# A transformer tower on one core: its front with Wv stored turned, one fp32 table and row statistics from the table

**Profile.** The page is one execution under the profiler, slowest core; times in us unless marked ns, Lnnn a source line. Parts: engine busy times, 40 slices in busy tenths (PEclk is TensorE's granted clock), DMA queues, the critical chain, the costliest instruction groups (busy, mean ns, idle before and its releaser), DMA issues.

```text
span 284.7 us, 5772 instructions
## 1 busy us (share of the span) xinstructions
PE 230.2 (81%) x1924; PEld 218.1 (77%) x1924; DVE 189.9 (67%) x590; ACT 129.1 (45%) x250; POOL 141.2 (50%) x181
## 2 busy tenths in 40 slices
PE   2638999899884033999999999999999999992291
PEld 1538957799873022899999999999999999991291
DVE  4558499999988999948525345566666655551580
ACT  3635386687850200042222356675766666650020
POOL 1193340176672022468877767766767776342000
PEclk9999999999995555599999999999999999997577
DMA  7833890590204991088124111111111211001948
GB/s 231 222 65 86 230 264 18 153 398 24 61 2 115 361 365 38 23 322 324 40 78 142 50 50 48 53 52 51 50 51 52 61 50 52 29 21 43 299 136 233
DMA packets 21832, 35.17 MB, mean 124 GB/s; under 512 B 6625, under 2 KB 14602, under 8 KB 21451
## 3 DMA queue, kind: packets, MB, share of 16 engines
q1 hardware_dynamic: 18482, 27.04, 30.8%
q0 software_dynamic: 3072, 6.69, 7.9%
q10 hardware_dynamic: 248, 1.07, 1.0%
HBM read 26.00 MB, written 8.79 MB: 122 GB/s over the span
## 4 chain that ended last, share of the span: by engine, by line
PE 67%; DVE 20%; DMA 5%; issue 3%; ACT 1%; POOL 1%; SPq 1%; POOLq 0%; DVEq 0%; ACTq 0%
PE ps L1006 15%; PE ps L1012 15%; PE ps L1027 15%; PE ps L1060 4%; PE ps L905 3%; DMA projb<-in_proj_b_dram 3%; DVE region_a L1325 2%; DVE region_a L1172 2%; PE ps L810 2%; PE ps L992 2%; DMA wall<-yk_dram 2%; PE ps L985 2%; PE ps L926 1%; PE ps L791 1%; DVE xslo L1157 1%
## 5 line engine op out<-in xcount | busy, mean ns | idle before, releaser
L570 POOL DMA_INDIRECT yk_dram<-yg,to x48 | 50.0, 1043 | 30.5 <-DVE yg L1449 26.5
L1434 DVE TENSOR_TENSOR hT<-sil,ps 128x512 f32<-128x512 f32 x48 | 33.0, 688 | 38.4 <-ACT sil L720 21.6
L564 POOL DMA_INDIRECT xg<-x2tab_dram,idx x48 | 48.2, 1004 | 18.7 <-issue 14.3
L713 ACT ACTIVATE xTb<-ps 128x128 f32<-128x128 f32 x48 | 13.3, 278 | 65.8 <-PE ps L992 65.7
L727 ACT ACTIVATE w_up<-wall 128x1024 f32 x32 | 33.9, 1058 | 12.4 <-issue 12.4
L1027 PE MATMUL ps<-w_down,hT 128*128 128x128 f32 x256 | 33.9, 275 | 0.0
L1006 PE MATMUL ps<-xTb,w_up 128*128 128x128 f32 x256 | 33.8, 275 | 0.0
L1012 PE MATMUL ps<-xTb,w_up 128*128 128x128 f32 x256 | 33.8, 275 | 0.0
L720 ACT ACTIVATE sil<-ps 128x512 f32<-128x512 f32 x48 | 28.1, 585 | 10.7 <-PE ps L1006 10.7
L1027 PEld LDWEIGHTS ps<-w_down,hT 128*128 128x128 f32 x256 | 31.2, 192 | 0.2 <-issue 0.2
L1012 PEld LDWEIGHTS ps<-xTb,w_up 128*128 128x128 f32 x256 | 31.2, 192 | 0.0
(11 more groups left out here) (214 smaller groups left out, 467.6 us busy)
## 6 DMA issues: line engine op xcount, KB each, us to landing
wall<-in_wexp_dram SPq DMA_DIRECT2D x16, 768.0 KB, 8.3
wall<-yk_dram SPq DMA_DIRECT2D x4, 672.0 KB, 7.9
yk_dram<-blank SPq DMA_DIRECT2D x8, 280.0 KB
out_dram<-region_b SPq DMA_DIRECT2D x8, 256.0 KB, 3.4
ids_wide<-in_ids_dram SPq DMA_DIRECT2D x1, 1792.0 KB, 12.1
wv<-in_wv_dram ACTq DMA_DIRECT2D x1, 1024.0 KB, 7.4
region_b<-in_pick_dram SPq DMA_DIRECT2D x1, 896.0 KB, 7.1
xg<-x2tab_dram,idx POOLq DMA_INDIRECT x48, 2.6
```

Of the source, the lines that this page charges most:

```text
L564: pool.indirect_dma_start(xg[:, b % NG8, :], None, x2tab, bass.IndirectOffsetOnAxis(idx[:, b:b + 1], 0))\
L570: pool.indirect_dma_start(yk_dram, bass.IndirectOffsetOnAxis(to[:, b:b + 1], 0), yg[:, b % 4, :], None)\
L1434: dve.tensor_tensor(hT[:, b % 2, :], sil[:, b % 2, :], ps[:, 2 + b % 2, :], ALU.mult).then_inc(s["gate_done"], 1)
```

**Old kernel.**

| what | value |
|---|---|
| time, median of 3 (lowest to highest) | 285.52 us (284.78 to 286.79) |
| the profiled execution, its time and span | 286.63 us, 284.7 us |
| TensorE (PE) busy | 230.2 us (81%) |
| VectorE (DVE) busy | 189.9 us (67%) |
| ScalarE (ACT) busy | 129.1 us (45%) |
| GpSimd (POOL) busy | 141.2 us (50%) |
| chain that ended last, by engine | PE 67%, DVE 20%, DMA 5%, issue 3% |

**Reference program.**

```python
h = concatenate([emb_table[ids], feats @ proj_w + proj_b])   # feats: |rfft(window * frames of one-hot ids)|, per frame
x = (h - mean(h)) / sqrt(var(h) + 1e-5)
Q1, Q2, K1, K2 = split(x @ Wqkv + bqkv, 4)
attn = softmax(Q1 K1^T * scale) - lam * softmax(Q2 K2^T * scale)
out = (attn @ (x @ Wv + bv)) @ Wo + bo                       # Wv: 128 x 2048, Wo: 2048 x 128
h = h + out
```

**Change tried.** Wv is stored turned by the host, with bv as one more column, so that eight chunks are multiplied by Wo ahead of the encoder and eight behind the rows, and the result is turned once at the end. The table is used whole in fp32; mean and variance are formed for each table row (for the embedding part and the encoded part), spread to the 1056 rows by small products, and put together there. Squares, sums and roots go in three pieces of 352 columns. Twelve small loads become one packed tensor, and one normalization in four goes to ScalarE. TensorE gets 24 products of ones and 4 more of the spectrum whose results nothing reads.

```diff
+EARLY_CHUNKS = 8
+STAT_AT = 256
+WARM_ONES, WARM_SPECTRUM = 24, 4
...
-        select = front("select", [112, C], F32R)[:, :]
-        table_hi, table_lo = (front(f"table_{n}", [112, D], F32R)[:, :] for n in ("hi", "lo"))
...
             sp.dma_start(frame_ids[:, :], d["frame_ids"]).then_inc(s["ids_in"], 16)
             sp.dma_start(kc[:, 0:K_EARLY], d["kc"][:, 0:K_EARLY]).then_inc(s["early_in"], 16)
+            sp.dma_start(projw[:, :, :], d["proj_w"].rearrange("(k v) o -> k v o", v=V)).then_inc(s["proj_in"], 16)
+            n = EARLY_CHUNKS
+            sp.dma_start(wo[:, 0:n, :], d["wo"][:, 0:n, :]).then_inc(s["wv_in"], 16)
+            sp.dma_start(wvx[:, 0:n, :], d["wvx"][:, 0:n, :]).then_inc(s["wv_in"], 16)
+            sp.dma_start(table[:, :], d["table0"]).then_inc(s["emb_in"], 16)
+            sp.dma_start(small[:, :], d["small"]).then_inc(s["small_in"], 16)
             sp.dma_start(kc[:, K_EARLY:K_ALL], d["kc"][:, K_EARLY:K_ALL]).then_inc(s["sel_in"], 16)
-            sp.dma_start(projw[:, :, :], d["proj_w"].rearrange("(k v) o -> k v o", v=V)).then_inc(s["proj_in"], 16)
-            sp.dma_start(projb[:, :], d["proj_b"].partition_broadcast(BF)).then_inc(s["projb_in"], 16)
-            sp.wait_ge(s["table_clear"], 1)
-            sp.dma_start(table[96:96 + V, 0:DE], d["emb"]).then_inc(s["emb_in"], 16)
-            sp.dma_start(wo[:, :, :], d["wo"].rearrange("(c p) n -> p c n", p=128)).then_inc(s["wo_in"], 16)
...
+            sp.dma_start(wo[:, n:VC, :], d["wo"][:, n:VC, :]).then_inc(s["wv2_in"], 16)
+            sp.dma_start(wvx[:, n:VC, :], d["wvx"][:, n:VC, :]).then_inc(s["wv2_in"], 16)
+            sp.dma_start(wqkv[:, :, :, :].rearrange("k m a n -> k (m a n)"), d["wqkv"]).then_inc(s["wqkv_in"], 16)
...
-            pool.memset(table[:, :], 0.0).then_inc(s["table_clear"], 1)
             pool.memset(ones[:, :], 1.0).then_inc(s["ones_set"], 1)
-            pool.wait_ge(s["early_in"], 16)
-            pool.tensor_copy(dft[:, :], kc[:, K_DFT:K_DFT + IM + NK]).then_inc(s["dft_ready"], 1)
             pool.memset(eps[:, :], EPS).then_inc(s["eps_set"], 1)
...
+            pool.memset(part[:, :], 0.0).then_inc(s["table_clear"], 1)
             pool.memset(minus_half[:, :], -0.5).then_inc(s["half_set"], 1)
-            pool.wait_ge(s["sel_in"], 16)
-            pool.tensor_copy(select, kc[0:112, K_SEL:K_ALL]).then_inc(s["select_ready"], 1)
-            pool.wait_ge(s["wo_in"], 16)
-            pool.wait_ge(s["bvT_saved"], 1)
-            pool.wait_ge(s["mag_done"], 1)
-            pool.tensor_tensor(bvw[:, :, :], wo[:, :, :], bvT[:, :].unsqueeze(2).to_broadcast([128, VC, D]),
-                               ALU.mult).then_inc(s["pool_own"], 1)
-            n, made = VC // 2, 1
-            while n:
-                pool.wait_ge(s["pool_own"], made)
-                pool.tensor_tensor(bvw[:, 0:n, :], bvw[:, 0:n, :], bvw[:, n:2 * n, :], ALU.add).then_inc(s["pool_own"], 1)
-                n, made = n // 2, made + 1
...
             act.dma_start(span_ids[:, :], d["span_ids"]).then_inc(s["spans_in"], 16)
-            act.dma_start(bvr[:, :], d["bv"].rearrange("(c p) -> c p", p=128)).then_inc(s["bv_in"], 16)
-            act.dma_start(wv[:, :], d["wv"]).then_inc(s["wv_in"], 16)
             act.wait_ge(s["eps_set"], 1)
             act.activation(std1[:, 0:1], eps[:, :], ACT.Sqrt).then_inc(s["act_own"], 1)
 
 
-            act.wait_ge(s["spec_done"], 1)
-            for m in range(2):
-                act.activation(sq[:, m, :].rearrange("k (n c) -> k n c", n=N3),
-                               ps[m * IM:m * IM + NK, 0:N3, 0:NC3], ACT.Square).then_inc(s["sq_done"], 1)
-            act.wait_ge(s["power_ready"], 1)
-            act.activation(mag[:, :], power[:, :], ACT.Sqrt).then_inc(s["mag_done"], 1)
+            for n in range(N3):
+                of = slice(n * NC3, (n + 1) * NC3)
+                act.wait_ge(s["spec_done"], n + 1)
+                for m in range(2):
+                    act.activation(sq[:, m, of], ps[m * IM:m * IM + NK, n, 0:NC3], ACT.Square).then_inc(s["sq_done"], 1)
+            for n in range(N3):
+                of = slice(n * NC3, (n + 1) * NC3)
+                act.wait_ge(s["power_ready"], n + 1)
+                act.activation(mag[:, of], power[:, of], ACT.Sqrt).then_inc(s["mag_done"], 1)
...
-            def save_wvT(g):
-                act.wait_ge(s["wvT_done"], g + 1)
-                act.activation(wvT[:, 4 * g:4 * g + 4, :], ps[:, WVT_BANKS[g], :].rearrange("p (t n) -> p t n", t=4),
-                               ACT.Copy).then_inc(s["wvT_saved"], 1)
-            save_wvT(0)
-            save_wvT(1)
-            for g in range(3):
+            def normalize_fourth(g):
+                t = 4 * g + 3
+                act.wait_ge(s["rstd1_ready"], 1)
+                act.wait_ge(s["hrow_saved"], g + 1)
+                act.activation(xrow[:, t, :], hrow[:, t, :], ACT.Identity, bias=less1[:, t:t + 1],
+                               scale=rstd1[:, t:t + 1]).then_inc(s["xrow_act"], 1)
+            def save_h(g):
                 act.wait_ge(s["hrow_done"], g + 1)
                 act.activation(hrow[:, 4 * g:4 * g + 4, :], ps[0:RT, g, :].rearrange("p (t n) -> p t n", t=4),
                                ACT.Copy).then_inc(s["hrow_saved"], 1)
-            act.wait_ge(s["act_own"], 2)
-            for g in range(3):
-                if g:
-                    save_wvT(1 + g)
-                act.wait_ge(s["var1_ready"], g + 1)
-                act.activation(std1[:, 4 * g:4 * g + 4], mv1[:, 4 * g:4 * g + 4, 1], ACT.Sqrt,
-                               bias=eps[:, 0:1]).then_inc(s["std1_ready"], 1)
-            for n in range(N3):
+            def save_xT(n):
                 act.wait_ge(s["xT_done"], n + 1)
                 act.activation(xT[:, n * NC3:(n + 1) * NC3], ps[:, 3 + n, 0:NC3], ACT.Copy).then_inc(s["xT_saved"], 1)
 
-            act.wait_ge(s["bqk_in"], 32)
+            save_h(0)
+            act.wait_ge(s["act_own"], 2)
+            act.wait_ge(s["var1_ready"], 1)
+            act.activation(std1[:, :], var1[:, :], ACT.Sqrt, bias=eps[:, 0:1]).then_inc(s["std1_ready"], 1)
+            save_h(1)
+            normalize_fourth(0)
+            save_h(2)
+            normalize_fourth(1)
+            save_xT(0)
+            normalize_fourth(2)
+            save_xT(1)
+            save_xT(2)
+            act.wait_ge(s["wvo_done"], 1)
+            act.activation(wvoT[:, :], ps[:, 7, 0:D + 1], ACT.Copy).then_inc(s["wvoT_saved"], 1)
...
+            pe.wait_ge(s["ones_set"], 1)
+            for i in range(WARM_ONES):
+                mm(ps[0:RT, 6, 0:RT], ones[:, :], ones[:, :], start=True, stop=True)
             pe.wait_ge(s["dft_ready"], 1)
-            pe.wait_ge(s["ohf_ready"], 1)
             for n in range(N3):
-                last = mm(ps[0:IM + NK, n, 0:NC3], dft[:, :], oh_frame[:, n * NC3:(n + 1) * NC3], start=True, stop=True)
-            last.then_inc(s["spec_done"], 1)
+                pe.wait_ge(s["ohf_ready"], n + 1)
+                mm(ps[0:IM + NK, n, 0:NC3], dft[:, :], oh_frame[:, n * NC3:(n + 1) * NC3], start=True, stop=True).then_inc(s["spec_done"], 1)
+            for i in range(WARM_SPECTRUM):
+                mm(ps[0:IM + NK, 6, 0:NC3], dft[:, :], oh_frame[:, 0:NC3], start=True, stop=True)
 
             pe.wait_ge(s["ohs_ready"], 1)
-            pe.wait_ge(s["ones_set"], 1)
             for n in range(N3):
                 last = mm(ps[0:RT, 3 + n, 0:NC3], ones[:, :], oh_span[:, n * NC3:(n + 1) * NC3],
                           start=True, stop=True)
             last.then_inc(s["cnt_done"], 1)
 
-            pe.wait_ge(s["sel_in"], 16)
-            pe.wait_ge(s["bv_in"], 16)
-            pe.transpose(ps[:, 6, 0:VC], bvr[:, :], eye[0:VC, 0:VC]).then_inc(s["bvT_done"], 1)
-            def turn_wv(g):
-                if g == 1:
-                    pe.wait_ge(s["bvT_saved"], 1)
-                if g >= 2:
-                    pe.wait_ge(s["wvT_saved"], g - 1)
-                for c in range(4 * g, 4 * g + 4):
-                    last = pe.transpose(ps[:, WVT_BANKS[g], (c % 4) * 128:(c % 4 + 1) * 128],
-                                        wv[:, c * 128:(c + 1) * 128], eye)
-                last.then_inc(s["wvT_done"], 1)
-            pe.wait_ge(s["wv_in"], 16)
-            turn_wv(0)
-            turn_wv(1)
+            def wv_times_wo(chunks):
+                for c in chunks:
+                    last = mm(ps[:, 7, 0:D + 1], wo[:, c, :], wvx[:, c, :], start=(c == 0), stop=(c == VC - 1), skip_group_check=True)
+                return last
+            pe.wait_ge(s["wv_in"], 32)
+            wv_times_wo(range(EARLY_CHUNKS))
 
             pe.wait_ge(s["proj_in"], 16)
-            pe.wait_ge(s["mag_done"], 1)
+            pe.wait_ge(s["mag_done"], N3)
             by_id = mag[:, :].rearrange("k (f v) -> k v f", v=V)
             for v in range(V):
-                last = mm(ps[0:BF, 0, 0:DS], by_id[:, v, :], projw[:, v, :], start=(v == 0), stop=(v == V - 1))
```

(174 more changed lines are left out.)

69 lines of the change are left out of this document (32 added, 37 removed).

**Outcome.** The kernel now needs 1.0% less time.

The changed kernel took 282.05 us (median of 15 runs, 281.04 to 284.23) against 285.29 us before (282.77 to 286.79): a ratio of 0.9896, 95% interval 0.9869 to 0.9923. The forecast was 273.0 us. The profiled execution took 281.59 us with a span of 279.7 us.

What follows compares the result with a forecast made beforehand. The first 34 us were taken as one dependent chain whose savings carry to the end: 2.7 + 1.2 + 3.7 + 6.1 - 0.6 = 13.1 us, with 0.6 us allowed for new waits. Predicted 273.0 us, between 268.5 and 278.0.

Steps and rivals of the forecast that it cites:

- the term for the table: Behind the encoder: high and low parts of the table go, a small add and statistics of 39 columns remain; 3.7 us gained.
- the adding up of the front: First 34 us, a single dependent chain to the first projection: 2.7 + 1.2 + 3.7 + 6.1 - 0.6 = 13.1 us saved.
- the front's gain does reach the end: Behind the first 34 us: the program is the same and TensorE work dominates, so the saving should carry to the end.
- let the encoder start near 9.3 us: Ahead of the encoder: squares, sums and roots overlap by thirds, start near 9.3 us instead of 12.0; 2.7 us gained.
- a wait of VectorE of 2.7 us: Behind the squares' end at 8.15 us: VectorE stood 2.7 us behind the turned bv; that detour goes.
- everything from the table to the first projection: Statistics by matmul, rows from one fp32 table, 16 product instructions: 7.7 us instead of 13.8, so 6.1 us gained.
- two copies: Ahead of the first maxima: two copies of about 0.3 us move in front, 0.6 us lost.
- The price of the encoder: Encoder: unread matmuls and early Wv times Wo products ahead of it; 2.6 us instead of 3.84, 1.2 us gained.
- The rival in the forecast: Early Wv and Wo half lands near 14 us, holds the encoder, TensorE stays slow: 289 us; slower given 0.02.

Runs made afterwards that it cites:

- the fill: The changed kernel with 17 unread matmuls on all 128 rows and columns (7, 5, 5) in place of its 28 unread ones: 280.71 us, ratio 0.9847.

**Why the prediction was wrong.**

The direction was right, and so was the term for the table; the sum was not: 273.0 us was forecast, 282.05 us came. The step that failed is the adding up of the front. The forecast counted waits that the change removes (13.1 us) and took it that the work put in their place costs little or runs at TensorE's fast price. Up to the first maxima of the softmax, where the front ends, 5.2 us were gained (41.95 to 36.72 us) in the profiled executions, which differ by 5.0 us as a whole. So the front's gain does reach the end, as the forecast assumed. Of the missing 7.9 us, 3.2 lie ahead of the encoder, 2.7 between table and first projection, 1.2 in the encoder, 0.7 behind the first projection and 0.1 in the table.

**What made the kernel faster is one part, the fp32 table.** Before, the table was split on VectorE into a high and a low part, 1.53 and 2.46 us, while TensorE had nothing to do. With only this taken out of the kernel before, it took 279.66 us against 285.75 us (ratio 0.98, interval 0.9758 to 0.9841). The forecast gave this term 3.7 us, and in the changed kernel the stretch from the end of the encoder until TensorE can use the table did shrink from 4.27 to 0.67 us. Alone it is worth more than its own length, as TensorE then also reached the fast price earlier: its clock first rose at 20.6 us instead of 31.7, and the first sixteen instructions of Wv times Wo took 2.02 us instead of 3.75.

**All else in the change together made it slower.** The whole change came to a ratio of 0.9896 (0.9869 to 0.9923), its table part alone to 0.98: the rest took back some 2.4 us of median. It does save 16 transposes of Wv, but puts work in front of what it saves:

- The early products. The forecast let the encoder start near 9.3 us, since the roots would be ready; they were, at 9.03 us. (It read the gain off a wait of VectorE of 2.7 us, most of which lay ahead of the end of the squares at 8.15 us: that wait ended at 8.82 us.) But it counted the products of Wv and Wo ahead of the encoder only as something that wakes TensorE, and not as 3.81 us in TensorE's list, begun at 8.69 us when Wv had landed. The chain reached the encoder at 12.50 us: 2.7 us were counted, 0.5 us were lost. The failure lies deeper than the order: with these products moved behind the rows the encoder started at 8.96 us, and the first projection came at 27.28 us instead of 27.41. TensorE was busy for 19.2 of the 20 us from 10 to 30 us, where it had been busy for 13.9 before: its own work, at the price it runs at, is the bound of the front, and the forecast added up waits that were removed where it should have added up TensorE's list.
- Statistics by matmul. The forecast gave 7.7 us to everything from the table to the first projection; the statistics (3.65 us) and the rows (4.22 us) alone took 7.9, and the stage took 10.4. With statistics and all normalization on VectorE as before, first projection and first maxima came 1.2 us earlier and the kernel took 280.59 us.
- First projection to first maxima. The forecast charged 0.6 us for two copies; the stage grew by 1.3 us, from 8.0 to 9.3. The copies take 0.4 us of the chain. With ScalarE's first high parts ahead of the saving of the third turned part and of Wv times Wo, the stage took 8.4 us. In the kernel's time this could not be told apart (281.48 us).

What is left between the table part alone and the whole change lies behind the front: in the profiled executions the first maxima are 1.1 us apart and the first product of an expert 1.9 us. Ahead of it stand 24 instructions that both kernels have from the one before and whose results nothing reads. They took 5.37 us in the changed kernel and 4.42 us with the table part alone, and the granted clock rose from 0.50 to 1.00 at 115.9 us in the one and at 112.8 us in the other.

**The price of the encoder was taken too low.** The forecast leaned on the fast price that the products had met later in the kernel before. That the rate matters in the front is shown: with 17 unread matmuls on the whole array the products ahead of the encoder took 1.87 us instead of 3.81, and the kernel 280.71 us; the 28 small ones of the change did not bring it (without them the kernel took 282.59 us). But the encoder was counted at 2.6 us and took 3.80 us, and 3.76 us with the clock high as well. Its price comes from its stationary operand, every sixteenth number of a row: with the 66 numbers as neighbours it took 2.05 us, and with both edits the kernel took 277.5 us (ratio 0.9706, interval 0.9652 to 0.9759). So the time forecast for the encoder can be had, but not with this layout.

The rival in the forecast, an early half of Wv that lands near 14 us, did not occur: it landed at 8.65 us.

The rows took 4.2 to 5.3 us in the kernels with statistics by matmul, and this goes with the clock: in the changed kernel the clock rose at 23.8 us, during the rows, while without the 28 unread matmuls it rose at 13.5 us, fell again at 16.9 us and left the rows wholly at the low level. What no run settles: why the clock takes the one course or the other, how much of the 2.4 us each part takes in the time and not only at the first maxima, and what the stored turn of Wv, the packed loads and the pieces of squares and roots are worth by themselves, as none of them was run alone.

**What to carry to other kernels.**

When a change removes the waits of an engine, add up that engine's list in the stretch before adding up the removed waits: work that is moved forward into a gap is paid in full once the gap is gone. Time a bundle of edits part by part, as one part here was worth nearly twice the whole (6.1 against 3.2 us). For small fp32 matmuls look at the layout of the stationary operand as well as at the clock: here it was worth 1.7 us of the encoder's 3.8.

**What the runs showed of the hardware.**

**A strided stationary operand has a price of its own.** With every sixteenth fp32 number of a row a weight load of 66 columns lasted 203 ns (median), and an encoder instruction took 0.119 us of the chain in the changed kernel, ahead of the clock's first rise, and 0.118 us at a granted clock of 1.00 behind the full-array matmuls. With neighbouring numbers the load lasted 137 ns and the instruction took 0.064 us, in two kernels, in both with the clock risen. The Trainium skill, "SBUF — State Buffer", section "Door 1: The DMA port swizzle", says that each access crossing into a new 16-byte line pays a penalty; the direction agrees with 0.118 against 0.064 us. That this is the cause, no run here shows. The Trainium skill, "TensorE: Matmul & The Clock Gate", section "LDWEIGHTS (loading the stationary operand)", puts a load at its number of columns / 1.2 in ns, which by estimate is 55 ns here. The spacing of 0.064 us with neighbours is near that, the strided spacing is not, and the loads' own records, 137 and 203 ns, are both longer.

**The clock fell while TensorE worked.** With the whole array filled first, the granted clock stood at 1.00 at 15.0 us and at 0.50 from 16.0 to 22.0 us, although TensorE had instructions in flight for the full time in these windows; what it had done before the fall was the encoder, a gap of 0.8 us, and part of the statistics. It rose again at 22.5 us, during the rows.

**The granted clock of a window says nothing ahead of the trace's first entry.** With the fill the windows read 1.00 from the start of the span on, also where seven fill matmuls took 0.45 us each; the first entry of the clock record is a rise at 5.4 us, and the next five took 0.22 us each. With the early products behind the rows, the rows took 5.26 us ahead of the first entry (23.5 us), and they took the same 5.26 us without the 28 unread matmuls, at a recorded 0.50. So early in a span the durations must be read, not that row.
